# The last tile's pairs and its first two layers in two halves of samples, and two layer parts moved into its Gram

**Trace summary.** The page is one execution under the profiler, slowest core; times in us unless marked ns, Lnnn a source line. Parts: engine busy times, 40 slices in busy tenths (PEclk is TensorE's granted clock), DMA queues, the critical chain, the costliest instruction groups (busy, mean ns, idle before and its releaser), DMA issues.

```text
span 103.0 us, 3583 instructions
## 1 busy us (share of the span) xinstructions
PE 97.4 (95%) x1560; PEld 87.9 (85%) x1560; DVE 65.2 (63%) x133; ACT 43.5 (42%) x73; POOL 59.3 (58%) x63
## 2 busy tenths in 40 slices
PE   4989999999999999899999999999999995999992
PEld 4956788888888889899999999999999894999990
DVE  4499999999999998994283311851244631232442
ACT  3699996999839629997121112001010010100000
POOL 3177877777777877887777777777777000000000
PEclk9999999999999999999999999999999999999999
DMA  2999999976827992221222743754226400143000
GB/s 63 318 314 321 407 392 377 329 252 146 336 86 212 441 373 74 61 51 25 57 51 57 229 109 73 200 117 105 57 61 221 94 7 0 32 153 70 1 0 0
DMA packets 8246, 16.15 MB, mean 157 GB/s; under 512 B 4388, under 2 KB 4391, under 8 KB 7975
## 3 DMA queue, kind: packets, MB, share of 16 engines
q1 hardware_dynamic: 5776, 11.30, 32.5%
q0 software_dynamic: 1792, 3.67, 13.8%
q10 hardware_dynamic: 662, 0.95, 2.5%
HBM read 14.15 MB, written 1.77 MB: 155 GB/s over the span
## 4 chain that ended last, share of the span: by engine, by line
PE 55%; POOL 27%; issue 9%; DMA 6%; DVE 1%; ACTq 1%
POOL rows L360 27%; PE gram L662 16%; PE acc L692 8%; PE acc L703 7%; PE acc L640 4%; PE acc L642 4%; PE turned L623 3%; DMA ids_i<-in_ids 3%; PE acc L673 3%; DMA rows<-in_tbl,ids_i 3%; PE turned L640 2%; PE turned L642 2%; PE turned L692 1%; PE gram L692 1%; PE acc L711 1%
## 5 line engine op out<-in xcount | busy, mean ns | idle before, releaser
L360 POOL DMA_INDIRECT rows<-in_tbl,ids_i x56 | 58.4, 1043 | 20.1 <-issue 16.8
L394 DVE TENSOR_SCALAR one_hot<-ids_bc,row_of 128x512 fp32r<-128x512 int16 (+1 forms) x55 | 32.9, 628 | 2.2 <-PE turned L642 1.6
L640 PE MATMUL turned<-one_hot,table_hi 128*128 128x512 f32 (+1 forms) x64 | 21.1, 349 | 0.4 <-DVE one_hot L394 0.4
L640 PE MATMUL acc<-one_hot,table_hi 128*128 128x512 f32 (+1 forms) x64 | 20.9, 345 | 0.0
L642 PE MATMUL turned<-one_hot,table_lo 128*128 128x512 f32 (+1 forms) x64 | 20.4, 337 | 0.0
L642 PE MATMUL acc<-one_hot,table_lo 128*128 128x512 f32 (+1 forms) x64 | 20.3, 337 | 0.0
L662 PE MATMUL gram<-vecs_t 128*27 128x27 f32 x1024 | 17.3, 227 | 1.3 <-issue 1.2
L662 PEld LDWEIGHTS gram<-vecs_t 128*27 128x27 f32 x1024 | 16.0, 150 | 2.6 <-issue 1.5
L406 DVE TENSOR_TENSOR table_lo<-table,table_hi 128x512 fp32r<-128x512 f32 (+1 forms) x28 | 16.6, 601 | 0.4 <-ACT table_hi L530 0.4
L593 ACT ACTIVATE gram_s<-gram 128x216 f32<-128x216 f32 x8 | 2.8, 354 | 30.3 <-PE gram L662 30.3
L640 PEld LDWEIGHTS turned<-one_hot,table_hi 128*128 128x128 f32 x64 | 12.1, 189 | 2.8 <-DVE one_hot L394 1.0
(11 more groups left out here) (53 smaller groups left out, 81.6 us busy)
## 6 DMA issues: line engine op xcount, KB each, us to landing
table<-in_hot SPq DMA_DIRECT2D x10, 512.0 KB, 5.9
w<-in_W_top SPq DMA_DIRECT2D x1, 1280.0 KB, 7.1
table<-in_hot SPq DMA_DIRECT2D x4, 256.0 KB, 3.5
ids_bc<-in_hot_ids SPq DMA_DIRECT2D x1, 1024.0 KB, 9.2
rows<-in_tbl,ids_i POOLq DMA_INDIRECT x56, 4.1
scratch<-gram_s SPq DMA_DIRECT2D x8, 108.0 KB, 2.1
scratch<-gram_s ACTq DMA_DIRECT2D x8, 108.0 KB, 2.3
pairs<-scratch SPq DMA_DIRECT2D x4, 156.0 KB
```

The costliest lines, as they stand in the source:

```text
L360: pool.indirect_dma_start(rows[:, t % RINGS, COLD.index(f), :], None, tables[f], bass.IndirectOffsetOnAxis(ap=ids_i[:, t, f:f + 1].bitcast ...
L394: nc.vector.tensor_scalar(two_of_hots(2 * p, c, h), ids_bc[:, 2 * p:2 * p + 2, hot_samples(h)], row_of[:, c:c + 1], None, ALU.is_equal).th ...
L640: nc.tensor.matmul(hot_bank(s, h), table_hi[:, s % SPLITS, c, :], picked, start=(c == 0), stop=False)
```

**Starting point.**

- Median of 3 runs: 105.7 us (104.79 to 106.08)
- The profiled execution: 104.8 us, its span 103.0 us
- Granted TensorE clock: 1.0 in all 40 slices
- TensorE busy, matmuls: 97.4 us of the span (95%), 1560 instructions
- Gram matmuls, L662: 1024 instructions, idle before them 1.3 us, of it 1.2 us "issue"
- Eviction of a layer part, L445: 20 times, 351 ns each over 128x128

**Reference program.**

```python
e = stack([tbl_f[ids[:, f]] for f in range(26)], axis=1)      # 512 x 26 x 128
combined = concatenate([dense[:, None, :], e], axis=1)        # 512 x 27 x 128
pairs = einsum('bnd,bmd->bnm', combined, combined)[:, TRIU_I, TRIU_J]   # 351 per sample
h = concatenate([dense, pairs, dense], axis=1)                # 607 wide
h = maximum(h @ W_top1 + b_top1, 0)                           # 512 wide
h = maximum(h @ W_top2 + b_top2, 0)                           # 256 wide
y = h @ W_top3                                                # 512 x 1
```

**Patch.** Tile 3's Gram copies go to `gram_s` as two halves of 64 samples (gangs 0 and 1, gangs 2 and 3), and each half is written to the scratch, brought back, and taken through the dense products, the first and the second layer by itself, over 64 columns; the output layer of tile 3 stays one piece. The output of tile 1 and the first part of tile 2's first layer stand between gangs 1 and 2 of Gram 3 instead of behind it. The order of the last 128 outputs is put back at the end on the host.

```diff
+    GH = G // 2
+    halves_of = {t: (None,) if t < T - 1 else (0, 1) for t in range(T)}
...
+        def last_dense(h):
+            return [("dense", T - 1, o, h) for o in range(O1)]
+        def last_one(h):
+            return [("one", T - 1, o, h) for o in range(O1)]
+        def last_two(h):
+            return [("two", T - 1, o, h) for o in range(O2)]
...
-        work += [("gram", 3, k) for k in range(GANGS)] + [("three", 1, 0)] + one(2)
-        work += [("dense", T - 1, o) for o in range(O1)] + rest(2)[:2] + one(3)[:1] + rest(2)[2:] + one(3)[1:] + rest(3)
+        work += [("gram", 3, 0), ("gram", 3, 1)] + [("three", 1, 0), ("one", 2, 0)] + [("gram", 3, 2), ("gram", 3, 3)] + one(2)[1:]
+        work += last_dense(0) + rest(2)[:2] + last_one(0) + rest(2)[2:] + last_two(0)
+        work += last_dense(1) + last_one(1) + last_two(1) + [("three", T - 1, 0)]
...
+            if t == T - 1:
+                h, k = divmod(k, GANGS // 2)
+                half = gram_s[:, t % 2, :, :].rearrange("p m g -> p (m g)")[:, N * GH * h:N * GH * (h + 1)]
+                return half.rearrange("p (m i) -> p m i", m=N)[:, :, SPAN * k:SPAN * k + SPAN]
             return gram_s[:, t % 2, :, SPAN * k:SPAN * k + SPAN]
...
-        def write(queue, t, samples):
-            queue.wait_ge(moved_act, GANGS // 2 * (t + 1))
-            queue.wait_ge(moved_dve, GANGS // 2 * (t + 1))
+        def write(queue, t, samples, half=None):
+            gangs = GANGS * t + (GANGS if half is None else GANGS // 2 * (half + 1))
+            queue.wait_ge(moved_act, gangs // 2)
+            queue.wait_ge(moved_dve, gangs // 2)
             for s in samples:
-                queue.dma_start(scratch[t, s], gram_s[G * s:G * s + G, t % 2, :, :].rearrange("p m g -> p (m g)")
-                                ).then_inc(written[t], 16)
-        def every(t, apart, first, count, units):
-            flat = scratch[t].rearrange("s n x -> s (n x)")[:, first * G:(first + apart * count) * G]
-            return flat.rearrange("s (n x) -> n s x", n=count)[:, :, 0:units * G]
-        def repack(queue, t, parts):
-            queue.wait_ge(written[t], 16 * Q)
+                src = gram_s[G * s:G * s + G, t % 2, :, :].rearrange("p m g -> p (m g)")
+                if half is None:
+                    to = scratch[t, s]
+                else:
+                    src = src[:, N * GH * half:N * GH * (half + 1)]
+                    to = scratch[t, s].rearrange("n x -> (n x)").rearrange("(h n x) -> h n x", h=2, n=G)[half]
+                queue.dma_start(to, src).then_inc(written[t, half], 16)
+        def every(t, half, apart, first, count, units):
+            wide = G if half is None else GH
+            at = first * wide + (G * N * GH * half if half else 0)
+            flat = scratch[t].rearrange("s n x -> s (n x)")[:, at:at + apart * count * wide]
+            return flat.rearrange("s (n x) -> n s x", n=count)[:, :, 0:units * wide]
+        def pairs_of(t, half):
+            if half is None:
+                return pairs[:, t % 2, :, :]
+            both = pairs[:, t % 2, :, :].rearrange("r s x -> r (s x)")
+            return both[:, 3 * Q * GH * half:3 * Q * GH * (half + 1)].rearrange("r (s x) -> r s x", s=Q)
+        def columns_of(half):
+            return slice(0, P) if half is None else slice(Q * GH * half, Q * GH * (half + 1))
+        def repack(queue, t, parts, half=None):
+            queue.wait_ge(written[t, half], 16 * Q)
             if t >= 2:
-                queue.wait_ge(acc_ready, acc_number["one", t - 2, O1 - 1] + 1)
+                queue.wait_ge(acc_ready, acc_number["one", t - 2, O1 - 1, None] + 1)
+            wide = G if half is None else GH
             for part in parts:
                 if part == 0:
-                    to = pairs[0:FULL, t % 2, :, :]
-                    src = every(t, APART, 1, FULL, 3)
+                    to = pairs_of(t, half)[0:FULL]
+                    src = every(t, half, APART, 1, FULL, 3)
                 else:
                     c = part - 1
-                    to = pairs[FULL:R, t % 2, :, c * G:c * G + G]
-                    src = every(t, N + 1, diagonal_at(FULL, c, N), SHORT, 1)
-                queue.dma_start(to, src).then_inc(repacked[t], 16)
+                    to = pairs_of(t, half)[FULL:R, :, c * wide:c * wide + wide]
+                    src = every(t, half, N + 1, diagonal_at(FULL, c, N), SHORT, 1)
+                queue.dma_start(to, src).then_inc(repacked[t, half], 16)
...
             for t in range(T):
-                write(sp, t, (0, 1))
-                repack(sp, t, (0, 1) if t == T - 1 else range(REPACKS))
+                for half in halves_of[t]:
+                    write(sp, t, (0, 1), half)
+                    repack(sp, t, range(REPACKS) if half is None else (0, 1), half)
...
-                    last = nc.vector.tensor_scalar(to[:, t % 2, o, :], layer_bank(kind, t, o), vec[:, bias:bias + 1], 0.0,
-                                                   ALU.add, ALU.max)
+                    last = nc.vector.tensor_scalar(to[:, t % 2, o, columns], layer_bank(kind, t, o, half)[:, columns],
+                                                   vec[:, bias:bias + 1], 0.0, ALU.add, ALU.max)
...
-                    if i == GANGS - 1:
+                    if t < T - 1 and i == GANGS - 1:
                         write(act, t, (2, 3))
-                        if t == T - 1:
-                            repack(act, t, (2, 3))
+                    if t == T - 1 and i % 2:
+                        write(act, t, (2, 3), i // 2)
+            for half in halves_of[T - 1]:
+                repack(act, T - 1, (2, 3), half)
...
-            def dense_part(t, o):
+            def dense_part(t, o, half=None):
                 if (t, o) == (0, 0):
                     pe.wait_ge(w1_ready, 1)
-                if t == T - 1 and o >= 2:
+                if half:
+                    pe.wait_ge(acc_kept, acc_number["one", t, o, 0] + 1)
+                if t == T - 1 and o >= 2 and not half:
                     pe.wait_ge(moved_dve if o % 2 else moved_act, GANGS // 2 * t + 1)
-                nc.tensor.matmul(layer_bank("one", t, o), w1[:, 0, o * P:o * P + P], dense_t[:, t * P:t * P + P],
+                samples = dense_t[:, t * P:t * P + P]
+                if half is not None:
+                    samples = samples.rearrange("d (s g) -> d s g", s=Q)[:, :, GH * half:GH * half + GH]
+                nc.tensor.matmul(layer_bank("one", t, o, half)[:, columns_of(half)], w1[:, 0, o * P:o * P + P], samples,
                                  start=True, stop=False)
-            def layer(kind, t, o):
+            def layer(kind, t, o, half):
                 oc = slice(o * P, o * P + P)
-                bank = layer_bank(kind, t, o)
-                if (kind, t, o) in in_turn[:2]:
+                columns = columns_of(half)
+                bank = layer_bank(kind, t, o, half)
+                unit = (kind, t, o, half)
+                if unit in in_turn[:2]:
                     pe.wait_ge(hot_kept, kept_at[S - 1, 1])
-                if (kind, t, o) in follows:
-                    pe.wait_ge(acc_kept, acc_number[follows[kind, t, o]] + 1)
+                if unit in follows:
+                    pe.wait_ge(acc_kept, acc_number[follows[unit]] + 1)
                 if kind == "one":
                     if t < T - 1:
                         dense_part(t, o)
                     if o == 0:
-                        pe.wait_ge(repacked[t], 16 * REPACKS)
+                        pe.wait_ge(repacked[t, half], 16 * REPACKS)
+                    wide = G if half is None else GH
                     for c in range(3):
-                        last = nc.tensor.matmul(bank, w1[0:R, 2 + c, oc],
-                                                pairs[:, t % 2, :, c * G:c * G + G],
+                        last = nc.tensor.matmul(bank[:, columns], w1[0:R, 2 + c, oc],
+                                                pairs_of(t, half)[:, :, c * wide:c * wide + wide],
                                                 start=False, stop=(c == 2))
                 elif kind == "two":
                     if (t, o) == (0, 0):
...
                     for c in range(O1):
                         if o == 0:
-                            pe.wait_ge(acc_kept, acc_number["one", t, c] + 1)
-                        last = nc.tensor.matmul(bank, w2[:, c, oc], h1[:, t % 2, c, :],
+                            pe.wait_ge(acc_kept, acc_number["one", t, c, half] + 1)
+                        last = nc.tensor.matmul(bank[:, columns], w2[:, c, oc], h1[:, t % 2, c, columns],
                                                 start=(c == 0), stop=(c == O1 - 1))
```

More of the change, by code:

```diff
@@ L186, in dlrm_tower @@
         moved_dve = sem("moved_dve")
-        written = [sem(f"written{t}") for t in range(T)]
-        repacked = [sem(f"repacked{t}") for t in range(T)]
+        written = {(t, half): sem(f"written{t}_{half or 0}") for t in range(T) for half in halves_of[t]}
```

(43 more changed lines are left out.)

**After the run.** The edit cost 4.0% of the run time.

The changed kernel takes 109.44 us (median of 4 runs, 109.38 to 110.44) against 105.47 us for the kernel before: ratio 1.040, 95% interval 1.031 to 1.049. It is slower. Each ratio in this document compares only executions that were not slowed, of two kernels measured together.

A forecast was written before the change was run, and what follows sets the result against it. TensorE was taken to bound the tail, so only its work and gaps count: 105.7 + 5.4 (added matmuls) - 1.2 (Gram 3 gap) - 0.1 (last eviction) = 109.8, a little perhaps hidden, so 109.6 us, range 107.6 to 110.6.

The forecast's parts named there:

- hidden: Whole kernel: a little of the added time may be hidden, so the sum of 109.8 us became 109.6 us.
- The added work: Tile 3's dense, first- and second-layer products: 48 recorded instructions become 96, 48 x 0.112 = +5.4 us, all on the path.
- The loads of 128x128 weights set the pace.: Tile 3's layer matmuls: weight loads take 112 to 113 ns each, so 64 columns cost as much as 128.
- The 1.20 us stop in the middle of tile 3's Gram matmuls: Gram 3's unbroken run: its "issue" gap goes with a layer part and an output part in the middle, about -1.2 us.
- Getting half of the pairs back earlier removes no wait: Tile 3's repack holds nothing up: its first pair matmul starts at once when tile 2's second layer ends, at 95.37.
- the closed gap alone leaves about 104.4 us: Rival for tile 3's layers: columns set the pace, about 56 ns an instruction, added work nothing; within 2% had 0.09.
- The last eviction: End of tile 3's second layer: the last eviction covers 64 columns instead of 128, about -0.1 us.

**Why the prediction was right, and where a step of it was not.**

The main cause of the loss is the second set of matmuls. Over two halves of 64 samples, tile 3's 24 dense, first- and second-layer matmuls become 48, and each takes as long as one over 128 samples: in the chain of waits these products took 5.53 us before and 10.69 us after. TensorE is the engine that the end waits for, and all of these products stand in that chain. When all of the change was kept but these products were made over all 128 samples at once, the kernel took 104.66 us, 0.997 of the kernel before (0.993 to 1.001), where the changed kernel took 109.44 us, 1.040 (1.031 to 1.049).

- **The time.** I forecast 109.6 us (107.6 to 110.6) and slower at 0.88; it is 109.44. That it came within 0.2 us is closer than the interval allows to expect, and the 0.2 us that I took off as "hidden" had no source.
- **The added work: 48 more instructions at 0.112 us, +5.4 us.** This held: +5.16 us in the trace. The kernel before with 64 columns in these products and nothing else changed still spent 112 ns on each instruction, and took 0.997 of its time (0.991 to 1.003).
- **"The loads of 128x128 weights set the pace."** This step was too narrow. By it, weights half as wide should have saved 2.7 us; the kernel with weights 64 wide under all 128 columns took 105.88 us, 1.007 of the kernel before (1.002 to 1.012), at 109 to 110 ns an instruction. With both sides at 64 the loads stood 58 ns apart. So in these products an fp32 instruction takes the time of the wider side, of the weights or of the columns, and the two are level at 128: taking from either alone brought nothing. For the changed kernel, which took from the columns alone, the forecast came out the same.
- The Trainium skill bears on both sides. "TensorE: Matmul & The Clock Gate", section "LDWEIGHTS (loading the stationary operand)", gives a load as its number of columns over 1.2 in ns, so 107 ns for 128 and 53 ns for 64; the traces, with 112 and 58 ns, lie 5 and 9% above that. "FP8 and Floating Point Precision", section "TensorE Precision Notes", says that true fp32 takes four passes through the array; as an estimate from that page, if a pass takes one column a cycle at 2.4 GHz (the granted clock was 1.0), 128 columns take 4 x 53 = 213 ns a matmul. The trace of the kernel with weights 64 wide, with two instructions of 109 ns, 218 ns, nearly agrees.
- **The 1.20 us stop in the middle of tile 3's Gram matmuls ("Gram 3") goes, -1.2 us.** This held for the changed kernel, at nearly its size: no gap is left in its Gram 3, and with Gram 3 back in one run, and the halves kept, a gap of 1.12 us returned and the stretch from Gram 3 to the last second-layer product grew by 1.03 us. The times of those two kernels, 111.19 and 109.44 us, point the same way, but their ratios to the kernel before, 1.051 (1.037 to 1.065) and 1.040, overlap.
- **"Getting half of the pairs back earlier removes no wait", and "the closed gap alone leaves about 104.4 us".** Here the step failed. I took from the old order that the pairs' trip to DRAM and back holds nothing up, and used that for the new one. In the trace of the kernel before, the last of tile 3's pairs landed at 94.95 us and the first product on them started at 95.21: a slack of 0.26 us, where closing the gap needs 1.20. The kernel before with only the new order took 104.89 us, 1.000 of the kernel before (0.996 to 1.004). Its gap was gone, and TensorE stood 1.26 us for the pairs instead in its profiled run, which is the longest of ten, since the work that had covered their trip now ran ahead of it. With halved transfers as well, and whole layers, the wait was 0.77 us. In the changed kernel there was none: the first half landed at 93.31 us and was first used at 93.95, the second landed at 94.19 and was first used at 99.70, behind 4.47 us of first- and second-layer products of the first half. So the gain of about 1 us was real in the changed kernel, but it was not to be had by the new order alone. That this term of the sum came out was luck in part: I had not counted the wait, and in this profile the halved layers, which cost 5 us, left the second half of the pairs time to land.
- **The last eviction.** I put its 64 columns at -0.1 us; it took 0.29 us in the chain instead of 0.36, as forecast.

**What to carry to other kernels.**

Before a stage is split along the moving columns, look at what else sets the time of its matmuls: where the fp32 weights are 128 wide, a matmul over 64 columns cost here as much as one over 128, so two halves cost twice; look in the trace for a run with few columns and full weights (here one column, 113 ns) to see it beforehand. And a gap on the path is worth its length only if the next thing that the engine waits for has slack left once the work moves: count that slack in the new order, not in the old.

**What the runs showed of the hardware that was not expected.**

In fp32 with weights 128 wide, 1, 64 and 128 columns cost the same (113, 112 and 112 ns an instruction), and weights of 64 under 128 columns were hardly cheaper (109 ns); only 64 of both came to 58 ns.

TensorE stopped for 1.08 to 1.42 us inside Gram 3 in all five kernels that ran its 256 short matmul instructions without a break, and in none of the three that put twelve longer ones behind the first 128. The profile names no releaser. In all five the queue that the profile calls `instruction` moved a block of 16 KB that started 1.3 to 1.5 us before the stop and landed 1.4 to 1.6 us before its end. So a wait for the engine's code is a candidate; no run here tests it, and what the stop is stays open.
